# A graph network's opening: uneven edge loads, wide one-hots, high weights first, biases picked by one-hots

### What does this kernel compute?

```python
h = relu(layernorm(x))
nodes = h @ Wn.T + bn                      # 768 -> 768
edge_proj = edge_attr @ We.T + be
for l in range(3):
    msgs = nodes[src] + nodes[dst] + edge_proj
    agg = segment_sum(msgs, dst, 128)
    c = concat([nodes, agg]) @ W1[l].T + b1[l]
    c = relu(layernorm(c) * g[l] + b[l])
    nodes = c @ W2[l].T + b2[l] + nodes
qkv = nodes @ Wqkv.T + bqkv                # then attention, @ Wo.T + bo, residual
# then a second network: layernorm, relu, graph attention with 12 heads
```

### What was edited?

The edge loads take 2, 4, 3 and 7 tiles in place of 4, 4, 4, 4, and x comes behind the second. The edge product is one run of matmuls with the transposes after tile 9, and the counts come after it. The warm-up has 24 matmuls in place of 46. A one-hot instruction makes several tiles at once. In the first product (`first_nodes`) the high weights are used before the low ones. The biases come from the host in three copies on 99 partitions; VectorE turns the copies into the three bf16 parts in place, and a matmul with a one-hot column, broadcast over 128 columns, picks a row of each part; it is 128 columns wide. Only the biases of the attention (bo and bqkv) still use copied rows, and their three DMAs are issued behind eight weight groups. All loads are issued by one queue.

```diff
-EF_LOADS = (0, 4, 8, 12, ET)
+EF_LOADS = (0, 2, 6, 9, ET)
-WARM, REST, GAP = 46, 24, 4
+SRC_FIRST, TURN_AT = 8, EF_LOADS[3]
+WARM, REST = 24, 24
-BIAS = {"1": (0, 0), "n": (0, L * D), "2": (32, 0), "o": (32, L * D), "qkv": (64, 0)}
+BIAS = {"1": 0, "n": L * D, "2": (L + 1) * D, "o": (2 * L + 1) * D, "qkv": (2 * L + 2) * D}
+BR = (5 * D + 2 * L * D) // 256
+BP = 3 * BR
+ROWS = 4 * D // 128
...
                 sp.dma_start(ef_sb[:, es, :], edge_rows(i)).then_inc(in_ef[i], 16)
-                if i == 0:
+                if i == 1:
                     sp.dma_start(x_sb[:], x).then_inc(in_x, 16)
-                if i == 2:
-                    load(0)
-            for g in range(1, G_N):
+            sp.dma_start(bias_sb[:], biases).then_inc(in_bias, 16)
+            sp.dma_start(ring[:, 0, 0:JU * HF], wstream[0, :, 0:JU * HF]).then_inc(in_first, 16)
+            sp.dma_start(ring[:, 0, JU * HF:GU * HF], wstream[0, :, JU * HF:GU * HF]).then_inc(in_slot[0], 16)
+            sp.dma_start(small[:], small_in).then_inc(in_small, 16)
+            load(1)
+            sp.dma_start(we_sb[:], we).then_inc(in_we, 16)
+            for g in range(G_N, SLOTS):
                 load(g)
             sp.wait_ge(bias_split, 1)
-            sp.wait_ge(brow_zero, 1)
-            r = 0
-            for i, rows in enumerate(((L + 1) * C, (L + 1) * C, L * C)):
-                for p in range(3):
-                    sp.dma_start(brow[32 * i + p:32 * i + p + 1, 0:rows * 128].rearrange("o (r n) -> o r n", n=128),
-                                 bias_p[r:r + rows, p, :]).then_inc(in_brow[i], 16)
-                r += rows
-            sp.dma_start(we_sb[:], we).then_inc(in_we, 16)
-            for g in range(G_N, GROUPS):
+            for p in range(3):
+                sp.dma_start(brow[p:p + 1, :].rearrange("o (r n) -> o r n", n=128),
+                             bias_p[(p + 1) * BR - ROWS:(p + 1) * BR, 128:256]).then_inc(in_brow, 16)
+            for g in range(SLOTS, GROUPS):
                 load(g)
...
             def bias(bank, name, at, start=False, wide=HF):
-                p, c = BIAS[name]
-                pe.matmul(bank[:, 0:wide], pick[:, p // 32, :], brow[:, c + at:c + at + wide],
-                          start=start, stop=False)
+                first = BIAS[name] + at
+                if name in ("o", "qkv"):
+                    first -= BIAS["o"]
+                    pe.wait_ge(in_brow, 48)
+                    pe.matmul(bank[:, 0:wide], ones[0:3, :], brow[:, first:first + wide], start=start, stop=False)
+                    return
+                pe.wait_ge(pick_ready, 3)
+                pe.wait_ge(bias_split, 1)
+                for i in range(wide // 128):
+                    half, row = divmod(first // 128 + i, BR)
+                    pe.matmul(bank[:, i * 128:(i + 1) * 128], pick[:, row:row + 1].to_broadcast([BP, 128]),
+                              bias_p[:, half * 128:(half + 1) * 128], start=start and i == 0, stop=False)
...
+                high_weights(0, 0)
+                high_weights(1, 0)
+                turn_counts()
+                low_weights(0, 0)
+                low_weights(1, 0)
+                high_weights(0, 1)
+                nodes_shift(0)
+                low_weights(0, 1)
+                edges_product()
+                high_weights(1, 1)
+                nodes_turn(0, 0)
+                low_weights(1, 1)
...
-            edge_features(range(0, ET // 2))
+            edge_features(range(0, TURN_AT))
             pe.wait_ge(consts, 3)
             xhat_turn(0)
-            edge_features(range(ET // 2, ET - 4))
+            edge_features(range(TURN_AT, ET)).then_inc(ef_psum, 1)
             pe.wait_ge(onehot_b, 2)
             for j in range(ET):
                 mm = pe.matmul(banks[6][:, 0:128], oh_srcb[:, j, :], oh_dstb[:, j, :], start=j == 0, stop=j == ET - 1)
             mm.then_inc(count_psum, 1)
-            edge_features(range(ET - 4, ET)).then_inc(ef_psum, 1)
-            nodes_product(0, 0)
+            first_nodes()
...
-            for j in range(ET):
-                ins = V.tensor_scalar(oh_dst[:, j, :], iota[:], idxf[:, 1, j:j + 1], None, ALU.is_equal)
+            def one_hots(out, which, a, b):
+                return V.tensor_tensor(out[:, a:b, :], iota[:].unsqueeze(1).to_broadcast([128, b - a, 128]),
+                                       idxf[:, which, a:b].unsqueeze(2).to_broadcast([128, b - a, 128]), ALU.is_equal)
+            for a, b in zip(EF_LOADS, EF_LOADS[1:]):
+                one_hots(oh_dst, 1, a, b).then_inc(onehot_f, 1)
+            one_hots(oh_srcb, 0, 0, SRC_FIRST)
             dve.wait_ge(in_x, 16)
             ...
+            one_hots(oh_srcb, 0, SRC_FIRST, ET).then_inc(onehot_b, 1)
+            split_biases()
+            hT_low(0, 0)
+            hT_low(0, 1)
+            low(0)
             dve.wait_ge(count_psum, 1)
```

More of the change, by code:

```diff
@@ L61 @@
 AGG_BANKS = H_BANKS[1:]
-BIAS = {"1": (0, 0), "n": (0, L * D), "2": (32, 0), "o": (32, L * D), "qkv": (64, 0)}
-BW = (L + 1) * D
-BT = 5 * D + 2 * L * D
-BR = BT // 128
+BIAS = {"1": 0, "n": L * D, "2": (L + 1) * D, "o": (2 * L + 1) * D, "qkv": (2 * L + 2) * D}
+BR = (5 * D + 2 * L * D) // 256
+BP = 3 * BR
+ROWS = 4 * D // 128
 def build(nc, x, idx, ef, wstream, we, wo, biases, small_in, out):
@@ L150, in build @@
         wt2 = small_at["wt"].rearrange("p (t o) -> p t o", t=2)
[L151 to L155, removed]
+        bias_sb = sb("bias_sb", [BP, 256])
+        bias_top = sb("bias_top", [BP, 2, 256], BF16)
+        bias_rest = sb("bias_rest", [BP, 256])
+        bias_p = sb("bias_p", [BP, 256], BF16)
+        less = sb("less", [BP, 2])
+        pick = sb("pick", [BP, BR], BF16)
+        brow = sb("brow", [3, ROWS * 128], BF16)
         stats = sb("stats", [128, 2, 6])
@@ L201, in build @@
             sem, ["in_x", "in_idx", "in_we", "in_wo", "in_small", "in_bias"])
-        in_brow = [sem(f"in_brow{i}") for i in range(3)]
         in_ef = [sem(f"in_ef{i}") for i in range(4)]
+        in_brow = sem("in_brow")
+        in_first = sem("in_first")
         in_slot = [sem(f"in_slot{i}") for i in range(SLOTS)]
@@ L212, in build @@
         bias_split = sem("bias_split")
-        brow_zero, pick_ready = sem("brow_zero"), sem("pick_ready")
+        pick_step, less_step, pick_ready = sem("pick_step"), sem("less_step"), sem("pick_ready")
         ef_psum, count_psum, vlr_psum = sem("ef_psum"), sem("count_psum"), sem("vlr_psum")
@@ L352, in _ @@
             nc.gpsimd.memset(w_res[:], 0.0).then_inc(wbd_zero, 1)
+            nc.gpsimd.memset(less[:], -1.0).then_inc(less_step, 1)
+            pool.wait_ge(less_step, 1)
+            for k in range(2):
+                nc.gpsimd.affine_select(out=less[:, k:k + 1], in_=less[:, k:k + 1], compare_op=ALU.is_ge, fill=0.0,
+                                        base=-BR * (k + 1), pattern=[[0, 1]], channel_multiplier=1).then_inc(pick_ready, 1)
+            nc.gpsimd.memset(pick[:], 0.0).then_inc(pick_step, 1)
+            for k in range(3):
+                pool.wait_ge(pick_step, k + 1)
+                nc.gpsimd.affine_select(out=pick[:], in_=pick[:], compare_op=ALU.not_equal, fill=1.0, base=-BR * k,
+                                        pattern=[[-1, BR]], channel_multiplier=1).then_inc(
+                                            pick_step if k < 2 else pick_ready, 1)
             pool.wait_ge(consts, 3)
@@ L364, in _ @@
         def _(pe):
-            bias_seen = []
             def bias(bank, name, at, start=False, wide=HF):
-                p, c = BIAS[name]
[L370 to L374, removed]
-                pe.matmul(bank[:, 0:wide], pick[:, p // 32, :], brow[:, c + at:c + at + wide],
-                          start=start, stop=False)
+                first = BIAS[name] + at
[10 more added lines that the diff above has]
+                              bias_p[:, half * 128:(half + 1) * 128], start=start and i == 0, stop=False)
             def products_hi(bank, j, his, his_ready=None, before=0, start=False, turn=None):
@@ L468, in passes_hi @@
                                 [hT_hi[:, part * HC + i, :] for i in range(HC)],
-                                hT_hi_ready, C * ver + part * HC, start=ver == 0 and part == 0, turn=turn)
+                                hT_hi_ready, C * ver + part * HC, turn=turn)
                 def passes_lo(half, part):
@@ L474, in passes_lo @@
                                 stop=part == 1)
[L476 to L482, removed]
+                first_chunks(ver, j0)
                 passes_lo(0, 0)
@@ L486, in nodes_product, with first_nodes, weigh_x, high_weights @@
                 passes_lo(0, 1)
-                if ver == 0:
-                    edges_product()
                 passes_hi(1, 1, turn=(ver, 0))
                 passes_lo(1, 1)
+            def first_nodes():
+                def weigh_x(half, part, his, weights, last=False):
+                    for i in range(HC):
```

(57 more changed lines are left out.)

### Where does the old version spend its time?

One profiled execution on the slowest core, in us unless ns is written; L12 is line 12 of the kernel. 1 busy time (PEld: TensorE's weight loads), 2 busy tenths in 40 slices (PEclk: granted clock), 3 DMA queues, 4 the chain that ended last, 5 costly groups with the idle time before them and its releaser, 6 DMA issues.

```text
span 152.7 us, 2622 instructions
## 1 busy us (share of the span) xinstructions
PE 143.9 (94%) x959; PEld 130.4 (85%) x959; DVE 129.6 (85%) x226; ACT 113.2 (74%) x213; POOL 3.8 (3%) x16
## 2 busy tenths in 40 slices
PE   6989989999999999999999999999999999989980
PEld 6978889898869898869989887999999999969870
DVE  6986698899989979989979988979795997877584
ACT  3059524896799799889699779689679597638972
POOL 6000300000000000000000000000000000000000
PEclk9999999999999999999999999999999999999999
DMA  4999899999999999995896994096000000000002
GB/s 146 347 409 411 262 417 420 435 419 425 425 425 415 419 422 425 408 398 181 302 343 232 333 401 168 0 338 282 0 6 0 0 0 0 4 0 0 0 0 103
DMA packets 5857, 37.12 MB, mean 243 GB/s; under 512 B 1044, under 2 KB 1622, under 8 KB 2390
## 3 DMA queue, kind: packets, MB, share of 16 engines
q1 hardware_dynamic: 5625, 36.77, 61.0%
q10 hardware_dynamic: 221, 0.20, 0.4%
HBM read 36.52 MB, written 0.39 MB: 242 GB/s over the span
## 4 chain that ended last, share of the span: by engine, by line
PE 71%; ACT 10%; DVE 7%; SPq 4%; DMA 4%; issue 3%; ACTq 0%; DVEq 0%
PE bank L396 19%; PE bank L385 17%; PE bank L388 17%; SPq L323 4%; DMA brow<-bias_p 4%; PE bank L541 3%; ACT w_hi L821 2%; ACT shared L952 2%; DVE shared L1004 2%; ACT shared L943 2%; PE bank L628 2%; PE bank L425 2%; ACT ring L962 2%; PE bank L454 2%; PE bank L419 1%
## 5 line engine op out<-in xcount | busy, mean ns | idle before, releaser
L1069 DVE TENSOR_TENSOR w_lo<-ring,w_hi 128x1152 fp32r<-128x1152 f32 (+2 forms) x52 | 69.0, 1352 | 5.7 <-ACT w_hi L821 5.6
L821 ACT CAST w_hi<-ring 128x1152 fp32r<-128x1152 f32 (+2 forms) x52 | 58.8, 1159 | 10.2 <-PE bank L396 5.3
L396 PE MATMUL bank<-w_hi,aggT_lo 128*128 128x384 f32 (+2 forms) x90 | 20.2, 339 | 0.0
L385 PE MATMUL bank<-w_hi,nodesT_hi 128*128 128x384 f32 (+2 forms) x78 | 19.5, 358 | 0.1
L388 PE MATMUL bank<-w_lo,nodesT_hi 128*128 128x384 f32 (+2 forms) x78 | 17.9, 337 | 0.0
L396 PE MATMUL bank<-w_hi,nodesT_lo 128*128 128x384 f32 (+2 forms) x78 | 17.8, 336 | 0.0
L388 PE MATMUL bank<-w_lo,aggT_hi 128*128 128x384 f32 (+2 forms) x72 | 17.5, 341 | 0.0
L385 PE MATMUL bank<-w_hi,aggT_hi 128*128 128x384 f32 (+2 forms) x72 | 16.8, 340 | 0.0
L396 PEld LDWEIGHTS bank<-w_hi,aggT_lo 128*128 128x128 f32 x90 | 15.4, 189 | 0.8
L388 PEld LDWEIGHTS bank<-w_lo,nodesT_hi 128*128 128x128 f32 x78 | 13.3, 188 | 1.0
L385 PEld LDWEIGHTS bank<-w_hi,nodesT_hi 128*128 128x128 f32 x78 | 12.8, 189 | 1.6 <-ACT nodesT_hi L799 0.6
(11 more groups left out here) (147 smaller groups left out, 227.3 us busy)
## 6 DMA issues: line engine op xcount, KB each, us to landing
ring<-wstream SPq DMA_DIRECT2D x26, 1152.0 KB, 10.1
ring<-wo SPq DMA_DIRECT2D x1, 2304.0 KB, 8.6
shared<-ef SPq DMA_DIRECT2D x4, 512.0 KB, 6.3
we_sb<-we SPq DMA_DIRECT2D x1, 768.0 KB, 5.8
x_sb<-x SPq DMA_DIRECT2D x1, 384.0 KB, 4.7
out<-ring SPq DMA_DIRECT2D x3, 128.0 KB, 1.7
small<-small_in ACTq DMA_DIRECT2D x1, 161.0 KB, 4.0
brow<-bias_p SPq DMA_DIRECT2D x6, 6.0 KB
```

The lines of the kernel that those rows point to most:

```text
L385: pe.matmul(out, his[i], high_part(j)[:, i, :], start=start and i == 0, stop=False)
L396: mm = pe.matmul(bank[:, 0:width(j)], los[i], high_part(j)[:, i, :], start=False, stop=stop and i == JU - 1)
L821: nc.scalar.copy(high_part(j), loaded(j)).then_inc(hi_ready, 1)
L1069: V.tensor_tensor(low_part(j), loaded(j), high_part(j).bitcast(F32), ALU.subtract).then_inc(lo_ready, 1)
```

### What were the times without the change?

| | before |
|---|---|
| time, median of 3 runs | 153.76 us (153.73 to 154.09) |
| time of the profiled execution | 155.28 us |
| its span | 152.7 us |
| PE busy | 143.9 us (94%) |
| DVE busy | 129.6 us (85%) |
| ACT busy | 113.2 us (74%) |
| chain that ended last | PE 71%, ACT 10%, DVE 7%, SPq 4%, DMA 4% |

### What was predicted before the run?

The prediction took TensorE to bound the opening and summed 0.65 + 0.5 + 0.3 - 0.3 - 0.1 = 1.05 us off 153.76, rounded to 1.0: 152.8 us, range 151.8 to 154.0.

### Did it help?

The kernel now needs 1.5% more time.

| kernel | median | ratio to before (95% interval) | span |
|---|---|---|---|
| before | 153.75 us | 1 | 152.7 us |
| changed | 156.3 us | 1.0148 (1.0125 to 1.017) | 154.0 us |
| changed, timed again | 155.62 us | 1.0115 (1.010 to 1.013) | 153.6 us |

The ratio is to the kernel before as timed in the same rounds; its median was 153.75 us in those of the first two rows and 153.93 in those of the last. The change makes the kernel slower, by 1.2 to 1.5%, or about 1.8 to 2.3 us by the ratios. The opening did get shorter. The loss is in the attention, which the opening does not touch, and a smaller one is in the layers.

A forecast was written before the change was run, and what follows sets the result against it.

The forecast's parts named there:

- TensorE bounds the opening: Opening: TensorE is the limit up to the first layer at 27.28 us, so less work there shortens the kernel.
- the stop at the bias copies: Opening, before the first layer: one visible TensorE stop, removed with the nine bias copies in the load queue; gain 0.65 us.
- The edge loads and the order of the edge product: Opening: half-size first edge load lets the edge product start about 0.7 us earlier; counted as 0.5 us gain.
- High weights first: Opening: TensorE goes on while the low weight parts are made, saving some 0.3 us of small waits.
- The next weight group: Opening: weights ScalarE awaited until 23.60 us land 2 to 3 us sooner; TensorE reads them at 27.5 us, so no gain.
- Six 128-wide bias matmuls: Each 768-wide bias: 0.48 us against 0.32; about 0.3 us lost in the opening, 0.1 in all in the layers.
- A shorter opening comes through in full: Layers after the opening: they run almost without a gap, so the opening's gain should reach the end.
- The other side: Edge product: 24 warm-up matmuls leave TensorE idle, half-rate matmuls make 2.00 us take 4; about 154.6 us; slower 0.16.

### Why was the prediction wrong?

The main cause of the slowdown is a side effect of how the late biases are read. The change contracts the eight matmuls for bo and bqkv over 3 partitions, where they had contracted over 128. Around each of them TensorE's next weight load starts 0.26 us behind the bias's own in place of 0.01 us, and from the start of the matmuls ahead to that of the matmuls behind it takes 1.52 us in place of 1.24, 0.28 us more. With the 128 rows put back, and all else of the change in place, the kernel went from a ratio of 1.0115 to 1.0022, 1.4 us faster; the 3 rows alone, put into the kernel before, made it 1.0109, 1.7 us slower. The prediction counted six one-hot matmuls for each 768-wide bias, in the opening and in the layers, and put nothing down for the attention, although the diff shows `ones[0:3, :]` for its biases. That is the step that failed: a term was missing, and at 1.4 to 1.7 us it is larger than the whole gain of 1.0 us that was forecast.

Point by point:

- *TensorE bounds the opening, and it gets about 1.15 us shorter.* Layer 0 starts at 26.08 us in place of 27.28, 1.20 us. That the two figures agree is luck. 0.65 us of the forecast was the stop at the bias copies, and that was peculiar to the profiled execution of before: a second profile of the same opening with the same nine copies has no such stop and reaches the first aggregation at 29.23 us in place of 30.02. Against that one the change gains 0.33 to 0.70 us there (28.90 and 28.53). A sign was at hand: the profiled execution had taken 155.28 us, where the timed ones took 153.73 to 154.09.
- *The edge loads and the order of the edge product give 0.5 us.* This was too small: the first weights start 0.87 us sooner in one profile and 1.46 in the other (15.06 and 14.47 against 15.93). The edge product starts 1.61 us sooner (4.15 in place of 5.76) where 0.7 was expected. The quickest edge load lands 2.8 us after its issue in place of 4.0, as the smaller load should; the rest, an estimate of 0.4 us from these figures, would be the shorter warm-up, which the prediction saw only as a danger. The two waits for edge features behind it (0.86 and 0.29 us in one profile, 0.30 and 0.21 in the other) take part of it back.
- *High weights first saves 0.3 us of small waits.* No such gain shows. From the first weights to layer 0 the old opening without the stop takes 10.57 us, and the changed kernel 11.02 and 11.24 us, of which the one-hot biases account for less than 0.1. In the new opening TensorE comes to the second half of the weights before they are there: ScalarE waits 2.21 to 2.42 us for them to land, and TensorE up to 0.32 us for ScalarE. There the opening is held up by the weight stream too, and no longer by TensorE alone. No run changed the order of the weights alone.
- *The next weight group comes 2 to 3 us sooner, as slack.* ScalarE's wait for it ended 1.05 us sooner, at 22.55 us in place of 23.60, about half of what was expected, and it stayed slack.
- *Six 128-wide bias matmuls cost 0.48 us against 0.32.* Too dear by about half. In the layer norm of layer 0 the six go from 40.81 us to the next matmul at 41.15, 0.34 us, and the two wide ones before took 41.85 to 42.19, 0.34 as well. The price of 0.08 us for a matmul was taken from the warm-up (whose row, 46 in 4.66 us, gives 0.10), a poor model for these. What the one-hot biases do cost shows in the kernel before with the new biases alone: from the first bias to the first aggregation it takes 10.42 us against 10.26 in the same opening with copied rows and no stop. That is 0.16 us, where 0.3 was expected. In the layers they cost about 0.08 us a layer, 0.24 in all where 0.1 was expected, and with the attention's biases made the same way 0.06 us for each of those.
- *A shorter opening comes through in full in the layers.* It did not. The three layers took 0.80 us more, of which about 0.25 us belongs to two of the 3-row biases in the third layer norm. Of the rest, 0.27 us went away when, with all biases picked by one-hot columns, the later tiles, which the change had moved by 640 bytes, were put back to their old addresses, and another 0.2 to 0.3 us is there with the one-hot biases in the old opening too.
- *The other side: cold matmuls after a short warm-up.* It did not happen. There was no idle microsecond: the shorter warm-up ended at 4.07 us and the edge product began at 4.15. The first 24 edge matmuls took 3.46 us, 0.14 us each, against 0.13 before (16 in 2.00 us), and the granted clock is 1.00 in both. The kernel did end slower, but by another way.

With the 3 rows taken out, the change comes to 1.0022 (0.9994 to 1.0049), no different from the kernel before: its opening is 0.47 us shorter than the one without the stop (28.76 against 29.23 us to the first aggregation), and its layers are 0.53 us longer (63.19 against 62.66). With the attention's biases picked by one-hot columns and the old addresses it measures 0.9981 (0.9963 to 0.9999), a gain that only just clears the noise.

### What carries over to other kernels?

A matmul over a few partitions is not the same price as one over 128 when it stands between full ones: look at the start of its neighbours, not at its own duration, or pad it with zero rows. Before a wait is counted as a gain, compare the profiled execution's own time with the timed ones; a wait seen in one execution that ran 1.5 us long may be that execution's alone. The span is the better measure where it is known: one execution of the kernel before took 154.88 us with a span of 151.9, as short as any. An engine that is made to start sooner gains only until it meets the next thing that did not move, here the weights. When a change resizes a tile, the later tiles move, and with that this kernel's layers changed by about half a per cent each.

### What did the runs show of the hardware?

- A bf16 matmul of 3x384 between fp32 matmuls of 128 rows: its weight load waits 0.26 us (0.16 for 128 rows), and the next load starts 0.26 us behind it (0.01 for 128 rows). The Trainium skill, page "TensorEngine Tiling (Array Packing)", section "Key Properties", states that changing the tiling mode drains TensorE, and the same page has row tiling for contractions of 64 and fewer rows. The traces fit that, a stop on either side; that the 3-row matmul runs in such a mode is not shown by them.
- The Trainium skill, page "TensorE: Matmul & The Clock Gate", section "Why this matters for your kernels", gives a single matmul over 32 rows the same time as one over 128. The instruction agrees here (0.33 and 0.34 us over 3 and 128 rows), but not what the kernel pays, 1.52 us against 1.24 from the matmuls ahead to those behind.
- The bias over 99 rows in three pieces paid little of this, 1.30 us against 1.23 to 1.24. Of the kernel's own matmuls, a group of eight over 96 rows (`kT,we_sb`) has its first weight load under the matmuls ahead (111.14 us, which run from 110.80 for 0.68 us), while the load of the two over 64 rows (`small`) in the opening waits 0.23 us. No run changed the rows of these, and other sizes between 3 and 99 rows were not run.
- Tiles moved by 640 bytes changed a layer of 24.4 us by 0.12 us. It shows in fp32 matmuls 384 wide: in the layers, three of them in a row mostly take 0.52 us from start to start of their groups with the old addresses and 0.53 with the new ones. For three 512 wide no difference shows, mostly 0.69 or 0.70 us with either.
